# The down product of a transformer layer as seven block products, product by product, with its weight differences made beside the up product

**Profile.** The page is one execution under the profiler, slowest core; times in us unless marked ns, Lnnn a source line. Parts: engine busy times, 40 slices in busy tenths (PEclk is TensorE's granted clock), DMA queues, the critical chain, the costliest instruction groups (busy, mean ns, idle before and its releaser), DMA issues.

```text
span 2835.0 us, 45555 instructions; the slowest of 8 cores (2827.3 to 2835.0 us)
## 1 busy us (share of the span) xinstructions
PE 2735.9 (97%) x14718; PEld 1428.8 (50%) x14944; DVE 1691.2 (60%) x2465; ACT 1095.3 (39%) x1654; POOL 69.2 (2%) x132
## 2 busy tenths in 40 slices
PE   5999999999999999999999899999999999999997
PEld 5566766766854444444344344444444444444443
DVE  5646456455357667666667665675765667443444
ACT  3323223222278888888933333332233331000003
POOL 0000000000000000000100000000000000000000
PEclk9999999999999999999999999999999999999998
DMA  8977787676334554222455645676654655646457
GB/s 209 229 155 175 159 185 199 223 193 187 120 94 95 122 115 113 78 94 72 146 151 150 123 80 93 125 149 112 118 117 78 145 123 177 145 87 119 75 130 270
DMA packets 75522, 392.12 MB, mean 138 GB/s; under 512 B 9376, under 2 KB 9376, under 8 KB 50080
## 3 DMA queue, kind: packets, MB, share of 16 engines
q0 software_dynamic: 19200, 178.79, 34.8%
q1 hardware_dynamic: 56096, 210.41, 22.2%
HBM read 462.51 MB, written 96.53 MB: 197 GB/s over the span
## 4 chain that ended last, share of the span: by engine, by line
PE 87%; DMA 5%; DVE 3%; issue 2%; ACT 2%; DVEq 0%; SPq 0%; ACTq 0%; POOLq 0%
PE ps L874 27%; PE ps L677 20%; PE ps L949 15%; PE ps L742 7%; PE ps L809 7%; PE ps L781 5%; PE ps L836 4%; ACT P L1076 2%; DMA raw<-wkb 1%; DMA xe<-x_all 1%; PE ps L621 1%; DMA wk_bf<-raw 1%; PE ps L884 1%; PE ps L641 1%; DMA xf<-x_all 1%
## 5 line engine op out<-in xcount | busy, mean ns | idle before, releaser
L1076 ACT ACTIVATE P<-ps 128x1024 bf16<-128x1024 f32 x512 | 518.2, 1027 | 89.5 <-PE ps L742 62.4
L874 PE MATMUL ps<-YB,uraw 128*128 128x512 bf16 x1458 | 329.2, 379 | 1.6
L809 PE MATMUL ps<-P,VB 128*128 128x512 bf16 x1006 | 298.0, 379 | 3.1 <-DVE Oun L1371 1.1
L1137 ACT COPY us<-ps 128x512 f32<-128x512 f32 x192 | 112.5, 587 | 446.8 <-PE ps L874 446.8
L1032 ACT COPY sc<-ps 128x256 f32<-128x256 f32 (+1 forms) x258 | 112.5, 437 | 424.4 <-PE ps L677 388.3
L1397 DVE TENSOR_TENSOR R<-P,P 128x1024 bf16<-128x1024 bf16 x256 | 176.5, 690 | 150.7 <-ACT P L1076 143.9
L1537 DVE TENSOR_TENSOR us<-ps,us 128x512 f32<-128x512 f32 x192 | 131.0, 690 | 208.6 <-ACT us L1137 112.3
L874 PE MATMUL ps<-YT,uS 128*128 128x512 bf16 x1004 | 232.2, 382 | 4.2 <-DVE YT L1457 3.0
L874 PEld LDWEIGHTS ps<-YB,uraw 128*128 128x128 bf16 x1488 | 145.6, 98 | 175.6
L742 PE MATMUL ps<-QT,km 128*128 128x512 bf16 x753 | 224.9, 379 | 6.4 <-ACT P L1076 4.1
L949 PE MATMUL ps<-comb,hs 128*128 128x512 bf16 x877 | 221.8, 379 | 2.5 <-ACT hs L1127 1.3
(11 more groups left out here) (167 smaller groups left out, 3862.5 us busy)
## 6 DMA issues: line engine op xcount, KB each, us to landing
uraw<-w POOLq DMA_DIRECT2D x31, 2048.0 KB, 16.1
xf<-x_all SPq DMA_DIRECT2D x28, 1024.0 KB, 10.0
draw<-w2b POOLq DMA_DIRECT2D x13, 2048.0 KB, 15.7
raw<-wvb POOLq DMA_DIRECT2D x11, 2048.0 KB, 17.3
vd<-stg SPq DMA_DIRECT2D x16, 1024.0 KB, 17.4
VB<-vd SPq DMA_DIRECT2D x16, 1024.0 KB, 8.9
raw<-wkb POOLq DMA_DIRECT2D x6, 2048.0 KB, 19.6
kd<-stg SPq DMA_DIRECT2D x12, 1024.0 KB, 13.5
```

What stands on the lines that cost most here:

```text
L809: last = e.matmul(bank(4 + hh), VB[h % 2][:, t * 128:(t + 1) * 128], P[m % 4][:, hh * 512:(hh + 1) * 512], start=(t == 0), stop=(t == TAU ...
L874: last = e.matmul(bank(b), left, token_part(p, YB, YT, kj, 0, 512), start=(p in ("P1", "P2", "P7") and kj == 0), stop=(kj == 7), skip_grou ...
L1076: e.activation(P[m % 4][:, :], ps[m % 2][:, :], AF.Exp, bias=EXP_SHIFT, scale=EXP_SCALE).then_inc(s_exp, 1)
```

**Starting point.**

| | us |
|---|---|
| median of 2 runs (2890.75 and 3144.67) | 3017.71 |
| the profiled execution's own time | 2836.88 |
| its span, on its slowest core | 2835.0 |
| TensorE busy in the span | 2735.9 (97%) |
| VectorE busy | 1691.2 (60%) |
| ScalarE busy | 1095.3 (39%) |
| spans of the eight cores | 2827.3 to 2835.0 |
| granted TensorE clock of the eight cores | 0.991 to 0.994 |

**Computes.**

```python
def attn(x):    # 16 heads of 128, softmax over all 4096 rows of the batch element
    q, k, v = x @ wq.T + bq, x @ wk.T + bk, x @ wv.T + bv
    return softmax_attention(q, k, v) @ wo.T + bo
def ffn(x):     # D = 2048, H = 8192
    hidden = silu(x @ W1.T) * (x @ W3.T)
    hidden = fwht(hidden)           # Walsh-Hadamard along 8192, times 1/sqrt(8192)
    return hidden @ W2.T
x = x + layernorm(attn(layernorm(x)))
x = x + layernorm(ffn(layernorm(x)))
```

**Modification.** W2 and the hidden rows are cut in two by two blocks (rows of the core, halves of the 8192 and of the 2048 columns), and the down stage runs seven products, E1, F2, d, c, b, e, a, of 256 matmuls each, one after the other, each over all eight banks; VectorE adds a finished product to K1, K17, G21 or C12, which stay on the chip to the end. The 32 slabs of W2 are loaded in passes 1 to 29 of up, their differences made by VectorE (`slab_sums`) and stored to DRAM (`wp`, `wq`), to be read by units of two slabs through a ring of seven buffers (and five more in the last product). Product F2 reads W2 itself, with the cast. The third up-weight buffer is gone; the other two are filled by quarters. The last butterfly level now works on hidden tiles (`first_quarters`, `last_quarters`) and not on weights; `dstg`, `od` and `combine` are gone. ScalarE scales the hidden tiles of the first two quarters by 2. The last rows are normalised in the order 4 to 7, 0 to 3, in halves.

```diff
+SLABS = [[] for w in range(NF)]
+for k in range(32):
+    SLABS[[w for w in range(1, 30) for z in range(2 if w in (8, 16, 24) else 1)][k]].append(k)
+NU = 16
+RING = 7
+OPS = ("E1", "F2", "d", "c", "b", "e", "a")
+TAIL = (4, 4, 4, 4, 4, 4, 8)
+FRESH = (True, True, True, False, False, True, True)
+ROWS = (4, 5, 6, 7, 0, 1, 2, 3)
...
-    w2_bf = nc.dram_tensor("w2_bf", [3, 128, 8192], BF16).ap()
-    od = nc.dram_tensor("od", [SP, D], F32).ap()
+    wp = nc.dram_tensor("wp", [32, 128, 4096], BF16).ap()
+    wq = nc.dram_tensor("wq", [32, 128, 2048], BF16).ap()
...
+    uring = [at(f"uraw{i}", 8192, BF16, 16 * i) for i in range(2)]
+    uraw = [at("ufirst", 8192, BF16, 190)] + [uring[f % 2] for f in range(1, NF)]
+    uS = [at(f"uS{i}", 6144, BF16, 32 + 12 * i) for i in range(2)]
...
+    slab = [at(f"slab{i}", 4096, BF16, 76 + 8 * i) for i in range(2)]
+    slabn = [at(f"slabn{i}", 2048, BF16, 92 + 4 * i) for i in range(2)]
...
+    Bu = [at(f"Bu{i}", 2048, BF16, 4 * i) for i in range(RING)]
+    Bx = [at(f"Bx{i}", 2048, BF16, a) for i, a in enumerate((84, 88, 92, 96, 120))]
+    K1 = at("K1", 4096, F32, 28)
...
+                def up_part(f, q):
+                    e.dma_start(out=uraw[f][:, q * 2048:(q + 1) * 2048], in_=w13[f, q]).then_inc(s_ur[f % 2][q], 16)
+                def load_slab(k):
+                    if k >= 2:
+                        e.wait_ge(s_ps[k % 2], 32 * (k // 2))
+                    e.dma_start(out=slab[k % 2][:, :], in_=w2b[k]).then_inc(s_pl[k % 2], 16)
+                e.wait_ge(s_om, 32)
+                for q in range(4):
+                    up_part(1, q)
+                e.wait_ge(s_oev, 32)
+                load_slab(0)
+                for q in range(4):
+                    up_part(2, q)
+                load_slab(1)
                 for f in range(1, NF):
...
+                    if f + 2 < NF:
+                        e.wait_ge(s_uS, 4 * f + 4)
+                        e.wait_ge(s_um, FM * f + 2)
+                        up_part(f + 2, 0)
+                    for k in SLABS[f - 1]:
+                        if k + 2 < 32:
+                            load_slab(k + 2)
+                    if f + 2 < NF:
+                        e.wait_ge(s_um, FM * f + 4)
+                        up_part(f + 2, 1)
+                        e.wait_ge(s_um, FM * f + 8)
+                        up_part(f + 2, 2)
+                        e.wait_ge(s_um, FM * f + 14)
+                        up_part(f + 2, 3)
+                e.wait_ge(s_um, FM * (NF - 1))
+                for i in range(2):
+                    e.wait_ge(s_ps[i], 32 * 16)
+                for p in range(7):
+                    for u in range(NU):
+                        t, i, before = unit_buffer(p, u)
+                        if p == 0:
+                            if u == 4:
+                                e.wait_ge(s_um, FM * NF)
+                            if u >= RING:
+                                unit_used(e, 0, u - RING)
+                        elif p == 6 and u >= 8:
+                            if u == 8:
+                                e.wait_ge(s_dm, 40)
+                            if u >= 13:
+                                unit_used(e, 6, u - 12)
+                        else:
+                            unit_used(e, *divmod(p * NU + u - RING, NU))
+                        lo = {"E1": 0, "c": 1024, "e": 2048, "d": 3072, "F2": 3072, "a": 0, "b": 1024}[OPS[p]]
+                        src = w2b if OPS[p] == "F2" else (wq if OPS[p] in "ab" else wp)
+                        e.dma_start(out=t.ap().rearrange("p (k n) -> p k n", k=2),
+                                    in_=src[2 * u:2 * u + 2, :, lo:lo + 1024].rearrange("k p n -> p k n")).then_inc(s_bl[i], 16)
...
+                    for c in SLABS[w]:
+                        e.wait_ge(s_pp, 4 * c + 4)
+                        e.dma_start(out=wq[c], in_=slabn[c % 2][:, :]).then_inc(s_ps[c % 2], 16)
+                        e.dma_start(out=wp[c], in_=slab[c % 2][:, :]).then_inc(s_ps[c % 2], 16)
...
+                def down_unit(p, u, banks):
+                    t = unit_buffer(p, u)[0]
+                    unit_landed(e, p, u)
+                    for kk in range(2):
+                        k = 2 * u + kk
+                        left_ready(p, k)
+                        for b in banks:
+                            if k == 0:
+                                bank_free(p, b)
+                            last = e.matmul(bank(b), rows_of(p, k, b // 2), t[:, kk * 1024 + (b % 2) * 512:kk * 1024 + (b % 2) * 512 + 512],
+                                            start=FRESH[p] and k == 0, stop=(k == 31), skip_group_check=not FRESH[p])
+                    return last
+                for p in range(7):
+                    for u in range(NU - TAIL[p]):
+                        if p == 0 and u < 4:
+                            down_unit(0, u, range(4))
+                            if u == 1:
+                                hadamard(NF - 1)
+                            if u == 3:
+                                for v in range(4):
+                                    down_unit(0, v, range(4, 8)).then_inc(s_du, 1)
                         else:
+                            down_unit(p, u, range(8)).then_inc(s_du, 1)
+                    for b in range(8):
+                        for u in range(NU - TAIL[p], NU):
+                            last = down_unit(p, u, (b,))
+                        last.then_inc(s_dm, 1)
...
+                def parts(f):
                     if f >= 2:
                         e.wait_ge(s_um, FM * (f - 1))
...
+                    a = [uraw[f][:, q * 2048:(q + 1) * 2048] for q in range(4)]
+                    c = [uS[f % 2][:, q * 2048:(q + 1) * 2048] for q in range(3)]
+                    up_weights(e, f, 2)
+                    up_weights(e, f, 3)
+                    e.tensor_tensor(c[0], a[2], a[3], ALU.add).then_inc(s_uS, 1)
+                    up_weights(e, f, 0)
+                    e.wait_ge(s_uS, 4 * f + 1)
+                    e.tensor_tensor(c[1], c[0], a[0], ALU.subtract).then_inc(s_uS, 1)
+                    e.tensor_tensor(a[2], a[0], a[2], ALU.subtract).then_inc(s_uS, 1)
+                    up_weights(e, f, 1)
+                    e.wait_ge(s_uS, 4 * f + 2)
+                    e.tensor_tensor(c[2], a[1], c[1], ALU.subtract).then_inc(s_uS, 1)
...
+                def slab_sums(k):
+                    t, n = slab[k % 2], slabn[k % 2]
+                    e.wait_ge(s_pl[k % 2], 16 * (k // 2 + 1))
+                    if k >= 2:
+                        e.wait_ge(s_ps[k % 2], 32 * (k // 2))
+                    e.tensor_tensor(n[:, :], t[:, 0:2048], t[:, 2048:4096], ALU.subtract).then_inc(s_pp, 1)
+                    e.wait_ge(s_pp, 4 * k + 1)
+                    e.tensor_tensor(t[:, 2048:3072], t[:, 2048:3072], t[:, 3072:4096], ALU.subtract).then_inc(s_pp, 1)
+                    e.tensor_tensor(t[:, 1024:2048], t[:, 1024:2048], t[:, 0:1024], ALU.subtract).then_inc(s_pp, 1)
+                    e.wait_ge(s_pp, 4 * k + 2)
+                    e.tensor_tensor(t[:, 3072:4096], t[:, 0:1024], t[:, 3072:4096], ALU.subtract).then_inc(s_pp, 1)
+                def first_quarters(s):
+                    reloaded(e, ("x", s, 0))
+                    reloaded(e, ("x", s, 1))
+                    a, b = (stages[2 * s + u].ap().rearrange("p (h n) -> p h n", h=2) for u in range(2))
+                    e.tensor_tensor(x_both(s, 0), a, b, ALU.add).then_inc(s_xq, 1)
+                    e.tensor_tensor(x_both(s, 1), a, b, ALU.subtract).then_inc(s_xq, 1)
+                def last_quarters(s):
+                    reloaded(e, ("h", s, 0))
+                    e.wait_ge(s_s3, 8)
+                    if s > 0:
+                        e.wait_ge(s_aq, 2 * s)
+                    e.tensor_tensor(A2[2 * s + 1][:, :], second[s][:, :], third[s][:, :], ALU.subtract).then_inc(s_aq, 1)
+                    e.wait_ge(s_aq, 2 * s + 1)
+                    e.tensor_tensor(A2[2 * s][:, :], second[s][:, :], third[s][:, :], ALU.add).then_inc(s_aq, 1)
+                    for u in (1, 0):
+                        t = A2[2 * s + u].ap().rearrange("p (h n) -> p h n", h=2)
+                        e.wait_ge(s_aq, 2 * s + 2 - u)
+                        e.scalar_tensor_tensor(t, x_both(s, u), -0.5, t, ALU.mult, ALU.add).then_inc(s_yy, 1)
+                    for z, u in enumerate((1, 0)):
+                        t = x_pair(1, s)[:, u * 512:u * 512 + 512]
+                        e.wait_ge(s_yy, 2 * s + 1 + z)
+                        e.tensor_tensor(t, A2[2 * s + u][:, 512:1024], t, ALU.add).then_inc(s_s1, 1)
+                    e.wait_ge(s_s1, 2 * s + 2)
+                    e.wait_ge(s_dm, 8)
+                    e.tensor_tensor(x_pair(0, s), x_pair(1, s), x_pair(0, s), ALU.subtract).then_inc(s_s2, 1)
+                def bank_out(p, b):
+                    cols = slice(b * 512, b * 512 + 512)
+                    e.wait_ge(s_dm, 8 * p + b + 1)
```

(184 more changed lines are left out.)

334 lines of the change are left out of this document (110 added, 224 removed).

**Estimate beforehand.** TensorE was taken to bound the down products: 2836.9 less 55.7 for matmuls and 5 for the tail gave 2776 us; 10 us of waits in up and 14 behind it made 2800 us, range 2766 to 2915.

**After the run.** Change in run time: +1.5%.

| | before | after |
|---|---|---|
| median of all runs, us | 2849.99 (10 runs) | 2905.36 (11 runs) |
| undisturbed runs, us | 2835.78 to 2868.59 | 2878.11 to 2905.36 |
| ratio of the undisturbed runs | | 1.0149, 95% interval 1.0099 to 1.0199 |
| the profiled execution: time, span | 2836.88, 2835.0 | 2905.36, 2903.8 |

The change made the kernel 1.5% slower; 1.3% faster was forecast. (In some executions all cores of a die run several per cent longer; those are left out of the ratios and of what follows.)

What follows compares the result with a forecast made beforehand.

Steps and rivals of the forecast that it cites:

- 256 matmuls fewer are worth 55.7 us: Down products: 1792 matmuls replace 2048 at 0.217 us each, all on TensorE's path, saving 55.7 us.
- The DMA engines are busy for 22 of 25 us in a pass, and the quarters hold in most passes, for 10 us in all: Up: DMA demand about 22 of 25 us per pass, last quarter has about 8 us to land; cost 10 us.
- The strongest way to a slower kernel, a saturated DMA at about 2905 us: Up: 4 us of wait in each of 29 passes, 116 us more, about 2905 us; slower overall had chance 0.22.
- VectorE takes the slab sums at 79% busy: Up: slab differences add about 3.2 us to VectorE's 16.6 in a pass of some 25 us; it fits.
- The start of down and the seams cost 14 us, VectorE's 65 us of work against 55 foremost: Behind up: about 65 us of VectorE work against 55 of the first product, plus reloads; 14 us of waits, seam evacuations included.
- The tail loses 5 us: End of kernel: the 19.2 us tail loses some 5; last row needs no reload of 1536 columns, leaves in halves.
- 2776 us before any waits: Whole kernel: floor of 2836.9 - 55.7 - 5 = 2776 us, before 24 us of waits.

**Why the prediction was wrong.**

The main cause of the measured outcome is that the slab traffic (the loads of W2 and the stores of its differences) filled the DMA engines beside the up products: they were busy for 0.96 of the time, so the quarters of the up weights came late, VectorE waited for them and TensorE for VectorE. Up took 868 to 896 us where it took 818, and 821 to 823, at a DMA share of 0.71, once the slabs moved a quarter of their bytes with every wait and transfer kept; that alone brought the kernel from 1.0149 to 0.9998 of before.

- **256 matmuls fewer are worth 55.7 us.** Right. The 1792 that are left are 389 us at 0.217 us each; with 14 reloads of hidden tiles in place of 48, down took 397.9 us on the best core, waits of 7.3 us among them.
- **The DMA engines are busy for 22 of 25 us in a pass, and the quarters hold in most passes, for 10 us in all.** This is the step that failed: the prediction called the engines near their limit and then priced the lateness of the loads at 10 us in all. In 650 us of up on core 0, q0 (the GpSimd queue: weights and slabs) moved 75.4 MB and q1 (the SyncE queue: stores) 55.1 MB, which took 73.0% and 22.6% of the engines' time. With the passes of before (817.8 / 32 = 25.6 us) 25.4 fit in that time. In the stretched kernel 23.7 did, so one pass asks for 0.956 x 650 / 23.7 = 26.2 us, more than the 25.6 it had. Three things make up the difference to 22: a MB on q0 cost 6.3 us and not 5.6, with the weights in 512 KB quarters beside the slabs (6.0 with quarters and no slabs, but 6.3 again with the slabs on a quarter of their partitions, at a share of 0.71, so what raised it is open); the MB of the profile are 10^6 bytes, so 2 MB of weights and 1 MB of slab are 3.15 of them; and 32 slabs fall into 29 passes. A quarter that landed in 5.3 us without slabs took 15.1 with them. Up grew by 51 to 62 us on cores 0 to 5; on cores 6 and 7 it grew by 77 to 79, some 26 of them from a stretch at a granted clock of 0.81. With the slabs' bytes cut, 3 to 5 stay. By the demand alone, 32 passes of 26.2 us would be some 21 us more than before. On core 0 up grew by 60.7: 43.8 are waits of TensorE, and the rest goes with a granted clock of 0.97 for 0.99. Why the waits came to more than the demand asks for, no run shows.
- **The strongest way to a slower kernel, a saturated DMA at about 2905 us.** The way is the one that happened, but it had been given as a side case; with the demand at 26.2 of 25.6 us it would have been the main one. That the median of all runs is 2905.36 is luck. The 2905 was a wait of 4 us in each of 29 passes, 116 us in all. On core 7, the slowest, VectorE waited 141.3 us for quarters, in 25 waits, and TensorE 42.0 us for VectorE behind them, in 14 waits of at most 8.6 us; VectorE has some 6 us of a pass to spare (76% busy), in which the smaller waits can vanish. The rest of that core's time is the granted clock, 0.93 in windows with such waits and 0.81 for 147 us, and what down did not win. Four of the six undisturbed runs took 2878 to 2885 us, on average 1.012 of before; in the other two some cores had a mean granted clock of 0.967 to 0.973, where no core of the four was under 0.977.
- **VectorE takes the slab sums at 79% busy.** Right: with the slabs' bytes cut and all 32 sums kept, it was busy 491.7 of 650 us (76%), and with the slab traffic gone up took at most 825 us.
- **The start of down and the seams cost 14 us, VectorE's 65 us of work against 55 foremost.** Too small, and for another reason. Down took 28 to 49 us over the 389 of its matmuls. In a hole on core 0, some 45 us into down (14 us idle, then a granted clock of 0.79), VectorE was idle most of the time and waited for reloaded tiles; with 14 reloads for 48 and the same work on VectorE, the wait for the first sums was gone and down 15 to 27 us shorter. The second hole, in the last product, is a unit load of 22.6 us beside the rows for the last norm.
- **The tail loses 5 us.** Wrong: 19.4 to 20.4 us against 19.0 to 20.4. The last row of before already left in halves and its reload had long landed; addition, statistics, root and normalisation of the last row and its store are the chain in both.
- **2776 us before any waits.** With the slabs at a quarter of their bytes and 14 of the 48 reloads, the kernel took 2808.88 to 2816.97 us, 0.991 of before. The 2776 us (before, less the matmuls, less 5 for the tail) needed down weights that are always there in time; TensorE waited 8 to 24 us in down by core, nearly all of it for them, up kept 3 to 5 us, and the tail gave nothing back.

The Trainium skill, page "DMA: Bandwidth & Descriptors", section "Issuing engines are not separate DMA queues", says that DMAs of the scalar, sync and gpsimd engines all run on the same 16 DMA engines and interleave there. The traces agree as far as they go: the two queues took 73.0% and 22.6% of the same engines, 0.956 together, and loads and stores both got later. The stores of hidden rows took 7.1 us before and 16.7 after at the same number and size, and 7.3 with the slab traffic left out; the slab stores are on their queue too, so this figure alone does not tell the queues apart.

**What to carry to other kernels.**

Where TensorE bounds a stage, the idle share of the DMA engines is a budget: add up demand in us per pass from the profile's own rows (share times stretch over MB, per queue), in its own MB. Where the demand passed the pass (26.2 of 25.6 us) the loads came in late, with the slab loads ahead of the quarters or behind them; with three whole buffers, at a share of 0.98, they were late too; at a share of 0.71 they were in time. What lies between was not measured, so treat a demand close to the pass as the main case and not as a side case. Before work is moved into such a stage, cut the new transfers to a quarter of their partitions with all waits kept: one such run prices the load on the DMA apart from the order. And look at the stretches where reloads, weights and stores meet (here the first 60 us and the last product of down) by themselves, not at the stage's mean.

**What the runs showed of the hardware.**

- A wait can cost more than itself. After 10.8 us of idle time on core 0 the granted clock was 0.64 in that 15 us window and 0.79 in the next one, means of stretches at 1.2 and at 2.4 GHz. TensorE was busy for 13.26 us of the next one but loaded 52 weights, where a full window has 70.
- On cores 6 and 7 the granted clock fell to 0.81 at about 2290 us and stayed there to the end of up with TensorE busy all the time; the other cores had no such stretch. Core 7 had just waited 7.8 us and core 6 6.8 us. Windows of core 7:

```profile
2250.00:2290.00 40.00, 31.87 (x147) 13.96 (x145) 21.39 (x31) 10.92 (x21) 4.24 (x8) 0.95 0.92 184
2290.00:2437.00 147.00, 147.00 (x561) 60.91 (x560) 89.03 (x124) 35.87 (x65) 10.80 (x19) 0.81 0.71 163
```

- Copies from DRAM to DRAM cost 7.9 us per MB with the cast and 4.4 without, against 6.3 and 2.7 for loads and stores of the same bytes, all with full engines.
